# Routed attention in one block: slots, heavy attention and the light projection in eight pieces, with the null row added by POOL

## The chip, the cores and the metric

One NeuronCore of a Trainium2 chip runs the whole program. The metric is device time in microseconds, from the first to the last instruction with what lies around them. The engines are TensorE (PE, which loads weights as PEld and multiplies), VectorE (DVE), ScalarE (ACT), GpSimd (POOL) and SyncE (SP, whose queue issues most transfers).

## The reference

Two layers run one after the other on `x` of 2 x 1024 tokens of 128 numbers. All arithmetic is float32. Layer 0 is an attention with a relative bias and a mixture of experts; neither is touched. Layer 1 is an attention that adds a light and a heavy branch, and a feed-forward layer whose weights and activations are rounded to a four-bit grid. The attention, cut to what matters here:

```python
def _forward(x, ...):
    light_out = _light_attn(x, ln_gamma, ln_beta, light_qkv_w, light_out_w)   # windows of 64, 8 heads, ends in out @ out_w
    idx_q, sc_q, rt_q = _route(x, q_route_tok, NQ)          # 20 rounds of coordinate descent, then the top 128 of 1024
    idx_kv, sc_kv, rt_kv = _route(x, kv_route_tok, NKV)
    heavy_out = _heavy_attn(rt_q, rt_kv, sc_kv, heavy_gamma, heavy_q_w, heavy_kv_w,
                            heavy_null_kv, heavy_out_w, rope_q, rope_k)       # RMS norm, rotation, 128 queries on 129 keys
    heavy_out = heavy_out * sc_q[..., None]
    out = jnp.broadcast_to(null_q_token, x.shape)
    out = out.at[jnp.arange(b)[:, None], idx_q].set(heavy_out)
    return light_out + out
```

So each token gets the light branch's row and, on top, either the heavy branch's row (128 tokens of a batch) or the null row.

## The kernel before

The program is a sequence of blocks. In a block each engine has an instruction list of its own, written out by hand, and semaphores order the engines; between two blocks all engines meet. There is no planner: the order in the code is the order on the engine.

The blocks that matter, in their order:

- `window_attention` (the window stage) does the light branch up to its output heads in `S.OTL`. It runs 32 steps, each for two heads and two tiles of 128 tokens. PE makes scores, DVE masks them, ACT takes exponentials, DVE inverts the sums, POOL scales the probabilities (L721), PE turns them and multiplies with v. Into the first 16 steps the rounds of the routing's descent are woven: PE sums (L793), ACT takes a logarithm, DVE computes `cd_neg_a` (L870), `cd_m` (L872) and `cd_w` (L873), and ACT takes the next exponential `cd_e` (L945). From step 17 on DVE chooses the best 128 tokens of each of four rows (two batches, queries and keys), eight a round (L880, L883).
- `route_slots` gives each chosen token a slot number: threshold (L1179), running sum (L1180) and product (L1181) on DVE, then PE turns the four rows of 1024 into columns (L1164, L1165), and DVE compares them with 1 to 128 into one-hot matrices `picks` (L1186). Beside it PE projects the light branch's heads with `light_wo` in four groups of four tiles, each tile with one more product of four rows (L1158) that adds the null row to tokens that no query slot took; DVE adds each group to `S.X` (L1194). The slot numbers also go out to memory and come back broadcast, for the one-hot matrix `slotT` (L1199), with which the heavy rows are put back into their places later.
- `routed_attention` rounds the feed-forward weights (`Fp4Weights.vector` on DVE, L1488 to L1496, and `Fp4Weights.gpsimd` on POOL, L1550 and L1552), which stands first in DVE's list, and does the heavy branch: the gather by `picks` (L1282), copies (L1420), RMS norm (L1422 to L1428), projections (L1300, L1302) and rotation on DVE (L1440 to L1446) and v (L1458) batch by batch, transposes (L1313), scores (L1323), softmax on DVE (L1467 to L1478, which ends with `p_ready`), output, and `heavy` (L1482).
- `normalize` with `Combine` beside it puts the heavy rows back (L994), adds them to `S.X` and normalises; `fp4_ffn` follows.

In the light projection a matmul of 128 x 128 by 128 in float32 shows as two instructions.

Of the kernel before, what the change touches and what calls it, by code (L numbers as in the profile page):

```python
# [4 lines left out]
FP32 = mybir.dt.float32  # L5
# [635 lines left out]
def window_attention(nc, S):  # L641
# [21 lines left out]
    FIRST_CHOICE = len(DESCENT) + 1  # L663
    CHOICE = {FIRST_CHOICE + n: n for n in range(R.ROUNDS) if FIRST_CHOICE + n < STEPS}
    with ExitStack() as held:
# [29 lines left out]
        @block.sync  # L695
        def _(sp):
            sp.wait_ge(R.scored, 1)
# [305 lines left out]
class Route:  # L1003
# [5 lines left out]
    def __init__(self, nc, held):  # L1009
# [22 lines left out]
        self.qkv_in = sem("light_qkv_in")  # L1032
        self.edges_zeroed = sem("light_edges_zeroed")
# [65 lines left out]
def route_slots(nc, S, a):  # L1099
    R = S.route  # L1100
    ROWS = R.ROWS
    sem = nc.alloc_semaphore
    hops, chain, iota_ready, ranked = R.hops, sem("slots_chain"), sem("iota_ready"), sem("ranked")
    columns_ready, places_in, unchosen_ready = sem("columns_ready"), sem("places_in"), sem("unchosen_ready")
    null_in, null_ready, light_ready, light_added = sem("null_in"), sem("null_rows_ready"), sem("light_out_ready"), sem("light_added")
    last_left = R.left[:, R.ROUNDS % 2, :]
    with ExitStack() as held:
        chosen = held.enter_context(nc.sbuf_tensor("chosen4", [ROWS, SEQ], FP32))
        ones4 = held.enter_context(nc.sbuf_tensor("ones4", [ROWS, SEQ], FP32))
        place = held.enter_context(nc.sbuf_tensor("place4", [ROWS, SEQ], FP32))  # L1110
        slot4 = held.enter_context(nc.sbuf_tensor("slot4", [ROWS, SEQ], FP32))
        gain = held.enter_context(nc.sbuf_tensor("gain4", [ROWS, 2, SEQ], FP32))
        col = held.enter_context(nc.sbuf_tensor("slot_col", [P, TPB, 2, ROWS], FP32))
        slot_rows = held.enter_context(nc.sbuf_tensor("slot_rows", [P, BATCH, SEQ], FP32))
        number = held.enter_context(nc.sbuf_tensor("slot_number", [P, SLOTS], FP32))
        slot_of_p = held.enter_context(nc.sbuf_tensor("slot_of_p", [P, 1], FP32))
        unchosen = held.enter_context(nc.sbuf_tensor("unchosen", [ROWS, SEQ], FP32))
        null_row = held.enter_context(nc.sbuf_tensor("null_row", [ROWS, DIM], FP32))
        null_rows = held.enter_context(nc.sbuf_tensor("null_rows", [ROWS, BATCH, DIM], FP32))
        light_ps = held.enter_context(nc.psum_tensor("light_ps", [P, TILES // 4, BANK], FP32))  # L1120
        col_ps = held.enter_context(nc.psum_tensor("col_ps", [P, TPB, 2, ROWS], FP32))
        block = held.enter_context(nc.Block())
        @block.sync
        def _(sp):
            sp.dma_start(null_row[:, :], a["L1_attn_null_q_token"].partition_broadcast(ROWS)).then_inc(null_in, 16)
            for b in range(BATCH):
                sp.dma_start(S.src[:, b * TPB:(b + 1) * TPB, DIM:DIM + 2 * ROPE],
                             a["rope_table"].rearrange("(i p) n -> p i n", p=P)).then_inc(places_in, 16)
            sp.wait_ge(ranked, 1)
            sp.dma_start(S.rank_dram, slot4[:, :]).then_inc(hops, 16)  # L1130
            sp.wait_ge(hops, R.RANK_OUT)
            for b in range(BATCH):
                sp.dma_start(slot_rows[:, b, :], S.rank_dram[b, :].partition_broadcast(P)).then_inc(hops, 16)
            sp.wait_ge(places_in, 32)
        @block.gpsimd
        def _(pool):
            pool.memset(ones4[:, :], 1.0).then_inc(iota_ready, 1)
            pool.iota(number[:, :], pattern=[[1, SLOTS]], base=1, channel_multiplier=0,
                      allow_small_or_imprecise_dtypes=True).then_inc(iota_ready, 1)
            pool.iota(slot_of_p[:, :], pattern=[[1, 1]], base=1, channel_multiplier=1,  # L1140
                      allow_small_or_imprecise_dtypes=True).then_inc(iota_ready, 1)
            pool.wait_ge(null_in, 16)
            pool.affine_select(out=null_rows[:, :, :], in_=null_row[:, None, :].broadcast_to([ROWS, BATCH, DIM]),
# [3 lines left out]
        def _(pe):  # L1147
            def project_light(g):
                for i in range(4 * g, 4 * g + 4):
# [5 lines left out]
                    if i == 0:  # L1155
                        pe.wait_ge(null_ready, 1)
                        pe.wait_ge(unchosen_ready, 1)
# [695 lines left out]
```

## Time and profile before

| what | us |
|---|---|
| median of 3 runs | 1400.63 (1399.11 to 1401.09) |
| the profiled execution, its own time | 1385.5 |
| its span, first to last instruction | 1383.8 |
| PE busy in the span | 1209.6 (87%) |
| DVE busy | 975.0 (70%) |
| ACT busy | 650.9 (47%) |
| POOL busy | 592.5 (43%) |

The profile is of one execution, so stretches and durations below are its own, counted from its first instruction. Busy shares are averages over stages with different limits. A group gives instructions of one line, engine and operation; a row in order of time gives start, duration, engine, line and, in brackets, the idle time ahead of it and what ended that. The granted clock of PE is given as a share of its full 2.4 GHz.

### The profile page before, as it was taken

How to read it: one execution, taken by the hardware profiler on the slowest of the kernel's cores; microseconds unless marked ns; L12 is line 12 of the kernel's file. 1: busy time of each engine (PE TensorE's matmuls, PEld its weight loads, DVE VectorE, ACT ScalarE, POOL GpSimd, SP SyncE). 2: the span in 40 equal slices, each digit the busy share in tenths (PEclk: the TensorE clock that was granted, in tenths of full speed). 3: DMA queues.
4: the chain of work that ended last, by engine and by line, in shares of the span. 5: the costliest groups of instructions: out<-in, count | busy, mean ns of one | idle time of the engine just before them, and what ended most of it. 6: DMA issues, size and time to landing. Idle time of an engine off the chain costs nothing. (4 is left out here: it accounts for less than half of the span.)

```text
span 1383.8 us, 20925 instructions
## 1 busy us (share of the span) xinstructions
PE 1209.6 (87%) x7037; PEld 725.7 (52%) x7037; DVE 975.0 (70%) x2159; ACT 650.9 (47%) x1290; POOL 592.5 (43%) x344
## 2 busy tenths in 40 slices
PE   5899999999999989999985899996799987966465
PEld 2344554555545545455543566663477666845344
DVE  4887887878878878788882544447477787264896
ACT  3665656665655646566560222222577772002221
POOL 1776676676667656676770000000133332020143
PEclk9999999999999999999997799997899996576697
DMA  5468667675676766756663000001000001010000
GB/s 165 116 147 211 148 148 196 148 204 147 151 197 146 193 148 151 201 145 147 152 147 86 23 23 12 23 12 31 2 2 1 3 1 47 9 37 1 1 8 23
DMA packets 73607, 129.87 MB, mean 94 GB/s; under 512 B 22556, under 2 KB 37856, under 8 KB 73456
## 3 DMA queue, kind: packets, MB, share of 16 engines
q1 hardware_dynamic: 69186, 115.63, 33.3%
q10 hardware_dynamic: 4320, 12.98, 3.1%
q8 instruction: 54, 0.88, 0.3%
q14 instruction: 47, 0.39, 0.1%
HBM read 26.64 MB, written 1.23 MB: 20 GB/s over the span
## 5 line engine op out<-in xcount | busy, mean ns | idle before, releaser
L431 POOL TENSOR_TENSOR probs<-probs,row_inv 128x1024 f32<-128x1024 f32 x256 | 479.3, 1893 | 213.6 <-DVE row_inv L385 213.6
L439 ACT ACTIVATE probs<-probs,neg_max 128x1024 f32<-128x1024 f32 x256 | 293.6, 1148 | 268.9 <-DVE neg_max L381 268.8
L381 DVE CUSTOM_DVE_ANT_0 probs<-scores,bias_table 128x1024 f32<-128x1024 f32 x256 | 301.3, 1212 | 31.4 <-PE scores L271 29.6
L337 PE MATMUL out_ps<-probsT,v 128*64 128x256 f32 x2048 | 256.0, 393 | 28.0 <-issue 21.1
L271 PE MATMUL scores<-kT,qT 64*128 64x512 f32 x1024 | 254.4, 615 | 12.7 <-DVE neg_max L381 12.5
L391 DVE STREAM_TRANSPOSE flat<-probs 128x1024 f32<-128x1024 f32 x192 | 234.0, 1231 | 27.2 <-DMA probsT<-flat 27.1
L337 PEld LDWEIGHTS out_ps<-probsT,v 128*64 128x64 f32 x2048 | 141.3, 139 | 178.7 <-issue 104.6
L271 PEld LDWEIGHTS scores<-kT,qT 64*128 64x128 f32 x1024 | 88.2, 186 | 130.5 <-issue 74.3
L548 PE MATMUL hidden_ps<-XT,w 128*128 128x512 f32 x256 | 118.4, 605 | 0.6 <-DVE hidden L618 0.6
L721 POOL TENSOR_TENSOR l_probs_n<-l_probs,l_inv 128x1024 f32<-128x1024 f32 x32 | 60.5, 1892 | 112.6 <-DVE l_inv L847 112.6
L1068 POOL MEMSET XLT<- 128x64 f32 x4 | 0.4, 151 | 233.3 <-POOLq L115 233.3
L385 DVE RECIPROCAL row_inv<-row_sums 128x1 f32<-128x1 f32 x256 | 39.3, 153 | 84.7 <-ACT probs L439 84.7
L580 ACT ACTIVATE silu<-hidden_ps 128x512 f32<-128x512 f32 x64 | 38.2, 597 | 129.0 <-PE hidden_ps L548 129.0
L618 DVE TENSOR_TENSOR hidden<-silu,hidden_ps 128x512 f32<-128x512 f32 x64 | 44.0, 688 | 68.5 <-ACT silu L580 68.5
L548 PEld LDWEIGHTS hidden_ps<-XT,w 128*128 128x128 f32 x256 | 47.2, 195 | 48.6 <-issue 47.1
L322 PE MATMUL turned<-ident,probs 128*128 128x128 f32 x512 | 70.0, 280 | 0.9 <-POOL probs L431 0.9
L558 PEld LDWEIGHTS y_ps<-w2s,hidden 128*128 128x128 f32 x512 | 60.7, 192 | 18.6 <-DVE hidden L618 18.1
L322 PEld LDWEIGHTS turned<-ident,probs 128*128 128x128 f32 x512 | 55.0, 141 | 26.9 <-issue 20.8
L293 PE MATMUL proj<-XT,w_qkv 128*128 128x512 f32 x120 | 65.7, 630 | 1.4 <-ACT kT L462 0.7
L1724 POOL TENSOR_TENSOR f_rounded_y<-f_rounded_y,f_magic 128x704 f32<-128x704 f32 (+1 forms) x12 | 18.5, 1538 | 112.8 <-DVE f_rounded_y L1496 112.8
L446 ACT ACTIVATE probsT<-turned 128x1024 f32<-128x1024 f32 x64 | 64.4, 1007 | 0.0
L558 PE MATMUL y_ps<-w2s,hidden 128*128 128x128 f32 x512 | 62.5, 275 | 1.4 <-DVE hidden L618 1.4
(267 smaller groups left out, 1602.8 us busy)
## 6 DMA issues: line engine op xcount, KB each, us to landing
probsT<-flat SPq DMA_DIRECT2D x1024, 96.0 KB, 2.1
bias_table<-bias_vec ACTq DMA_DIRECT2D x12, 960.0 KB, 9.3
bias_table<-bias_vec SPq DMA_DIRECT2D x4, 960.0 KB, 7.8
w<-in_L_ffn_w SPq DMA_DIRECT2D x16, 128.0 KB, 2.1
X<-in_L_attn_x SPq DMA_DIRECT2D x2, 512.0 KB, 5.3
w2s<-in_L_ffn_w SPq DMA_DIRECT2D x8, 128.0 KB, 2.2
slot_rows<-rank_dram SPq DMA_DIRECT2D x2, 512.0 KB
out<-X SPq DMA_DIRECT2D x4, 256.0 KB, 2.3
```

Source lines behind the costliest of these rows:

```text
L271: last = pe.matmul(scores[:, h, half * BANK:(half + 1) * BANK], qT[h * DH:(h + 1) * DH, b, t * P:(t + 1) * P], kT[h * DH:(h + 1) * DH, b, ...
L293: pe.matmul(product(u, n), W[:, parity, which, :], tokens, start=True, stop=True).then_inc(projected, 1)
L322: last = pe.transpose(turned[:, kb * P:(kb + 1) * P], probs[:, m % RING, 0, kb * P:(kb + 1) * P], S.ident[:, :])
L337: last = pe.matmul(out_ps[h * DH:(h + 1) * DH, cols], v[:, b, kb, h * DH:(h + 1) * DH], probsT[:, slot, :, 2 * h:2 * h + 2, kb * BLOCK:(kb ...
L381: dve.tensor_tensor_reduce(probs[:, m % RING, h, :], scores[:, h, :], table[:, parity, h, t * P:t * P + SEQ], -1.0, 3e38, ALU.add, ALU.min ...
L391: dve.transpose(flat[:, G % FLAT_RING, :, 2 * h + s - 1, :].rearrange("p q (k j) -> p q k j", j=BLOCK), probs[:, m % RING, h, :].rearrange ...
L431: pool.tensor_tensor(probs[:, m % RING, h, :], probs[:, m % RING, h, :], inv[:, m % RING, h:h + 1].broadcast_to([P, SEQ]), ALU.mult).then_ ...
L439: act.activation(probs[:, m % RING, h, :], probs[:, m % RING, h, :], ACT.Exp, bias=neg_max[:, m % RING, h:h + 1], scale=-1.0, accum_out=su ...
L446: act.activation(probsT[:, G % GROUP_RING, :, s, :].rearrange("p q (k j) -> p k q j", j=BLOCK), turned[:, :].rearrange("p (k q j) -> p k q ...
L548: last = pe.matmul(hidden_ps[:, half, n, :], w13[:, parity, n, half * P:(half + 1) * P], S.XT[:, c * BANK:(c + 1) * BANK], start=True, sto ...
L558: last = pe.matmul(y_ps[:, j % 2, t * P:(t + 1) * P], hidden[:, j % 2, half, t * P:(t + 1) * P], w2s[:, parity, half, :], start=half == 0, ...
L721: pool.tensor_tensor(probs_n[:, s % RING, :, :, :].rearrange("p h t k -> p (h t) k"), probs[:, s % RING, :, :, :].rearrange("p h t k -> p ...
```

## The change

`route_slots` is gone. Its slot work stands at the head of `routed_attention`; its preparations (ones, the two iotas, the rope table, the null row, and the gain rows) move into the window stage, the arithmetic among them to POOL. The four-row products are gone: POOL adds the null row to all of `S.X` in four operations between its scalings of the window stage, and `heavy` has the null row subtracted. The light projection is eight pieces of two tiles on one PSUM bank, put between the steps of PE's list; DVE adds a group after every second piece. The gather waits for `picks` row by row. The squares of the norm move from DVE to ACT. The rounding of the feed-forward weights moves behind the softmax in DVE's list, in front of `heavy`, and its loads behind the other weights in SP's list; its wide work space lies in `S.XT`. The line comparing `slotT` stands there too.

The diff, cut to its core:

```diff
 def window_attention
+    NULL_PARTS = {4 * n + 2: n for n in range(4)}
         def _(sp):
+            sp.dma_start(R.null_row[:, :], a["L1_attn_null_q_token"].partition_broadcast(P)).then_inc(R.extras_in, 16)
+            for b in range(BATCH):
+                sp.dma_start(S.src[:, b * TPB:(b + 1) * TPB, DIM:DIM + 2 * ROPE], a["rope_table"]...).then_inc(R.extras_in, 16)
         def _(pool):
+            pool.memset(R.ones4[:, :], 1.0).then_inc(R.made_on_pool, 1)
...
+            pool.wait_ge(R.extras_in, 48)
             for s in range(STEPS):
+                if s in NULL_PARTS:
+                    rows = S.X[:, 4 * NULL_PARTS[s]:4 * NULL_PARTS[s] + 4, :]
+                    pool.tensor_tensor(rows, rows, R.null_row[:, None, :].broadcast_to([P, 4, DIM]), ALU.add).then_inc(R.null_added, 1)
+                if s == FIRST_CHOICE + 2:
+                    pool.wait_ge(R.hops, R.SCORE_IN)
+                    pool.wait_ge(R.made_on_pool, 3)
+                    pool.tensor_tensor(R.gain4[:, :], R.ones4[:, :], R.score4[:, :], ALU.subtract).then_inc(R.made_on_pool, 1)
+                if s == FIRST_CHOICE + 3:
+                    pool.wait_ge(R.made_on_pool, 4)
+                    pool.tensor_tensor(R.gain4[:, :], R.gain4[:, :], R.score4[:, :], ALU.add).then_inc(R.made_on_pool, 1)
                 pool.wait_ge(inverted, s + 1)
-def route_slots(nc, S, a):
...
 def routed_attention
         def _(sp):
-            S.fp4_weights.sync(sp)
             sp.dma_start(kvw[:, :, :], ...)
...
+            S.fp4_weights.sync(sp)
+            sp.wait_ge(ranked, 1)
+            sp.dma_start(S.rank_dram, slot4[:, :]).then_inc(hops, 16)
...
         def _(pe):
+            def light(piece):
+                g = piece // 2
+                if piece == 0:
+                    pe.wait_ge(R.wo_in, 16)
+                if piece % 2 == 0 and g > 0:
+                    pe.wait_ge(light_added, g)
+                for i in range(2 * piece, 2 * piece + 2):
+                    for pair in range(L1_PAIRS):
+                        last = pe.matmul(ps[:, LIGHT_BANK, (i % 4) * P:(i % 4 + 1) * P], S.OTL[:, pair, i * P:(i + 1) * P],
+                                         R.light_wo[:, pair, :], start=pair == 0, stop=pair == L1_PAIRS - 1)
+                if piece % 2 == 1:
+                    last.then_inc(light_ready, 1)
+            pe.wait_ge(R.made_on_pool, 5)
+            turn_columns(R.gain4, gain_cols)
+            light(0)
+            pe.wait_ge(ranked, 1)
+            turn_columns(slot4, slot_cols)
+            light(1)
+            pe.wait_ge(R.extras_in, 48)
+            pe.wait_ge(gains_placed, 1)
             for row in range(ROWS):
+                pe.wait_ge(picks_made, row + 1)
...
             last.then_inc(kvw_turned, 1)
+            light(2)
+            light(3)
             pe.wait_ge(normed, ROWS)
...
                 last.then_inc(k_ready, 1)
+                light(4 + 2 * b)
+                light(5 + 2 * b)
...
         def _(act):
+            for row in range(ROWS):
+                act.wait_ge(got_copied, row + 1)
+                act.activation(sq[:, row, :], got[:, row, 0:DIM], ACT.Square, accum_out=ssq[:, row:row + 1]).then_inc(squared, 1)
+            act.wait_ge(squared, ROWS)
+            act.activation(norm[:, :], ssq[:, :], ACT.Sqrt).then_inc(rooted, 1)
             act.wait_ge(kvw_turned, 1)
...
         def _(dve):
-            S.fp4_weights.vector(dve)
+            link(dve.tensor_scalar(chosen[:, :], last_left, 0.0, None, ALU.is_lt))
...
+            add_light(0)
             for row in range(ROWS):
                 dve.wait_ge(picked, row + 1)
+                dve.tensor_copy(got[:, row, :], ps[:, row, 0:GATHER_W]).then_inc(got_copied, 1)
...
+            add_light(1)
...
                 ins.then_inc(v_done, 1)
+                add_light(2 + b)
...
                                   ALU.mult).then_inc(p_ready, 1)
+            dve.wait_ge(hops, R.RANK_IN)
+            for b in range(BATCH):
+                dve.tensor_scalar(S.slotT[:, b, :], S.slotT[:, b, :], R.slot_of_p[:, :], None, ALU.is_equal)
+            S.fp4_weights.vector(dve)
             for b in range(BATCH):
                 dve.wait_ge(y_ready, b + 1)
-                dve.tensor_scalar(S.heavy[:, b, :], ..., ALU.mult).then_inc(y_done, 1)
+                dve.scalar_tensor_tensor(S.heavy[:, b, :], ..., R.null_row[:, :], ALU.mult, ALU.subtract).then_inc(y_done, 1)
```

## Rows read from the trace of the kernel before

**Rows 1.** Stretches: from:to, length, busy time (count) of PE, PEld, DVE, ACT, POOL, granted clock.

```profile
1161.70:1207.30 45.60, 45.35 (x176) 38.27 (x176) 15.03 (x18) 0.00 (x0) 2.08 (x4) 0.50 0.13 36
1207.30:1214.10 6.80, 5.79 (x18) 5.82 (x19) 1.95 (x3) 0.00 (x0) 0.00 (x0) 0.50 0.70 181
1214.10:1222.00 7.90, 7.90 (x50) 7.88 (x49) 7.62 (x10) 0.00 (x0) 4.09 (x3) 0.99 0.27 46
1232.40:1241.40 9.00, 5.49 (x6) 1.87 (x7) 5.30 (x15) 0.00 (x0) 0.00 (x0) 0.68 0.00 0
1284.20:1288.20 4.00, 3.81 (x32) 3.65 (x32) 2.63 (x12) 1.49 (x2) 0.00 (x0) 1.00 0.01 4
```

**Rows 2.** Groups by line, 1161 to 1208: busy us, mean ns of one | idle before.

```profile
L1153 PE MATMUL light_ps<-light_wo,OTL 128*128 128x128 f32 x128 | 33.2, 441 | 3.4 <-PEq L665 3.4
L1158 PE MATMUL light_ps<-null_rows,unchosen 4*128 4x128 f32 x32 | 12.7, 497 | 0.2 <-POOL null_rows L1143 0.2
L1186 DVE TENSOR_TENSOR picks<-slot_number,slot_col 128x1024 f32<-128x1024 f32 x4 | 4.6, 1220 | 0.0
```

**Rows 3.** In order of time, `route_slots`: start, duration, engine, line.

```profile
1161.75 2.05 PE L1153 MATMUL light_ps<-light_wo,OTL 128*128 128x128 f32 x8 [3.37 <-PEq L665]
...
1164.39 0.67 DVE L1179 TENSOR_SCALAR chosen<-left 4x1024 f32<-4x1024 f32 x1
...
1167.41 1.21 DVE L1181 TENSOR_TENSOR slot<-place,chosen 4x1024 f32<-4x1024 f32 x1
...
1172.53 0.23 PEld L1164 LDWEIGHTS col_ps<-ident,slot 4*128 4x128 f32 x1
...
1174.31 0.24 PE L1165 MATMUL col_ps<-ident,gain 4*128 4x4 f32 x1
```

**Rows 4.** In order of time, from the gather to the norm.

```profile
1208.32 13.66 PE L1282 MATMUL h_ps<-gathered_from,picks 128*128 128x194 f32 x64 [1.04 <-PEq L1107]
...
1225.68 1.15 DVE L1420 COPY h_got<-h_ps 128x194 f32<-128x194 f32 x4
...
1229.59 0.87 DVE L1428 TENSOR_SCALAR h_xs<-h_got,h_rnorm 128x128 f32<-128x128 f32 x4
```

**Rows 5.** In order of time, from the first projection to the second `heavy`.

```profile
1232.41 2.08 PE L1300 MATMUL h_ps<-h_qw,h_xsT 128*128 128x512 f32 x2 [0.78 <-ACT h_xsT L1372]
...
1248.48 1.06 PE L1313 MATMUL h_ps<-ident,h_qk 128*128 128x128 f32 x8 [1.69 <-DVE h_qk L1446]
...
1250.81 1.68 PE L1323 MATMUL h_ps<-h_kT,h_qT 64*128 64x129 f32 x16 [1.27 <-ACT h_kT L1377]
...
1269.72 1.23 DVE L1478 TENSOR_TENSOR h_p<-h_e,h_inv 128x1032 f32<-128x1032 f32 x1
...
1283.62 0.35 DVE L1482 TENSOR_SCALAR heavy<-h_ps,h_got 128x128 f32<-128x128 f32 x1 [2.35 <-PE h_ps L1351]
```

**Rows 6.** In order of time: the weight rounding's first operation on DVE, its last on POOL.

```profile
1212.80 1.22 DVE L1488 TENSOR_REDUCE fw_small<-f_wraw 88x64 f32<-88x1024 f32 x1 [4.80 <-DMA f_wdraw<-in_L_ffn_w_down]
...
1226.84 0.79 POOL L1552 TENSOR_TENSOR f_wdq<-fw_handed,fw_scale 128x352 f32<-128x352 f32 x1
```

**Rows 7.** The page's costliest groups, whole span: busy us, mean ns | idle before.

```profile
L548 PE MATMUL hidden_ps<-XT,w 128*128 128x512 f32 x256 | 118.4, 605 | 0.6 <-DVE hidden L618 0.6
L721 POOL TENSOR_TENSOR l_probs_n<-l_probs,l_inv 128x1024 f32<-128x1024 f32 x32 | 60.5, 1892 | 112.6 <-DVE l_inv L847 112.6
```

**Rows 8.** In order of time, DVE: the comparison for `slotT`.

```profile
1186.10 1.41 DVE L1199 TENSOR_SCALAR slotT<-slot_rows,slot_of_p 128x1024 f32<-128x1024 f32 x2
```

**Rows 9.** In order of time, the window stage's descent, at its start and later.

```profile
996.01 3.74 POOL L721 TENSOR_TENSOR l_probs_n<-l_probs,l_inv 128x1024 f32<-128x1024 f32 x2 [16.81 <-DVE l_inv L847]
...
998.21 1.59 DVE L873 TENSOR_SCALAR cd_w<-s,cd_neg_a,cd_m 128x32 f32<-128x32 f32 x1
...
1012.71 0.30 DVE L873 TENSOR_SCALAR cd_w<-s,cd_neg_a,cd_m 128x32 f32<-128x32 f32 x1
1013.04 0.23 ACT L945 ACTIVATE cd_e<-cd_w 128x32 f32<-128x32 f32 x1 [1.11 <-DVE cd_w L873]
```

More of the change, by code:

```diff
@@ L1097, in scalar, with routed_attention @@
         act.wait_ge(self.gb_in, 32)
[L1099 removed]
+def routed_attention(nc, S, a):
     R = S.route
[L1101 to L1143, printed above, removed]
[L1144 to L1201 removed]
@@ L1203, in routed_attention @@
-def routed_attention(nc, S, a):
+    last_left, spare_left = R.left[:, R.ROUNDS % 2, :], R.left[:, (R.ROUNDS + 1) % 2, :]
     ROWS, KEYS = 4, SLOTS + 1
@@ L1249, in routed_attention @@
         oT = held.enter_context(nc.sbuf_tensor("h_oT", [P, L1_PAIRS, P], FP32))
-        S.fp4_weights.work_space(nc, held)
+        S.fp4_weights.work_space(nc, held, S.XT[:, :].rearrange("p (n c) -> p n c", n=2))
         ps = held.enter_context(nc.psum_tensor("h_ps", [P, 8, BANK], FP32))
+        slot_cols, gain_cols = [ps[:, bank, 0:TPB * ROWS].rearrange("p (t r) -> p t r", r=ROWS) for bank in (6, 5)]
+        LIGHT_BANK = 7
         block = held.enter_context(nc.Block())
@@ L1279, in _, with turn_columns @@
         def _(pe):
+            def light(piece):
[10 more added lines that the diff above has]
+                    last.then_inc(light_ready, 1)
+            def turn_columns(rows, cols):
+                for t in range(TPB):
+                    last = pe.transpose(cols[:, t, :], rows[:, t * P:(t + 1) * P], S.ident[0:ROWS, 0:ROWS])
+                last.then_inc(columns_turned, 1)
+            pe.wait_ge(R.made_on_pool, 5)
[6 more added lines that the diff above has]
+            pe.wait_ge(gains_placed, 1)
             for row in range(ROWS):
+                pe.wait_ge(picks_made, row + 1)
                 for t in range(TPB):
@@ L1329, in turn_probs @@
                     pe.wait_ge(p_copied, 3 * b)
+                else:
+                    pe.wait_ge(light_added, 4)
                 for h in range(L1_HEADS):
@@ L1364, in _ @@
         def _(act):
+            for row in range(ROWS):
+                act.wait_ge(got_copied, row + 1)
+                act.activation(sq[:, row, :], got[:, row, 0:DIM], ACT.Square,
+                               accum_out=ssq[:, row:row + 1]).then_inc(squared, 1)
+            act.wait_ge(squared, ROWS)
+            act.activation(norm[:, :], ssq[:, :], ACT.Sqrt).then_inc(rooted, 1)
             act.wait_ge(kvw_turned, 1)
@@ L1368, in _ @@
                                ACT.Copy).then_inc(kvw_copied, 1)
-            act.wait_ge(squared, 1)
-            act.activation(norm[:, :], ssq[:, :], ACT.Sqrt).then_inc(rooted, 1)
+            act.wait_ge(w_in, 160)
             act.wait_ge(xs_turned, 1)
@@ L1510, in __init__, with work_space @@
         self.down = held.enter_context(nc.sbuf_tensor("f_wdq", [P, self.inner], FP32))
-    def work_space(self, nc, held):
+    def work_space(self, nc, held, wide):
         self.gate_up_raw = held.enter_context(nc.sbuf_tensor("f_wraw", [self.rows, 2, self.WB, DIM], FP32))
@@ L1515, in work_space @@
         widths = (2 * self.WB * DIM, self.inner)
-        self.wide = held.enter_context(nc.sbuf_tensor("fw_wide", [P, 2, widths[0]], FP32))
+        self.wide = wide
         self.small = held.enter_context(nc.sbuf_tensor("fw_small", [P, 2, widths[0] // 16], FP32))
```

119 lines of the change are left out of this document (52 added, 67 removed).

## The prediction

> **What bounds the kernel now.** I read the table of stretches first, then the groups by line of the stage that the change dissolves, then the order of time from there to the last normalisation. The stretch 1161.7 to 1207.3 is the block `route_slots`: TensorE (PE) is busy for 45.35 of 45.60 us, at a granted clock of 0.50, the lower of its two levels (1.2 GHz), from end to end [rows 1]. The groups say with what: 128 instructions of the light projection and 32 of the four-row product with the null row [rows 2]. PE sets this stage's end; VectorE (DVE) works 15 us in it and mostly waits.
>
> From 1208.3 on, in `routed_attention`, nothing is full. Each step waits for the one before on another engine, so the length of that chain is the time. Two things in it are not the attention's own: the gather is done at 1221.98, but DVE takes its result up at 1225.68, because it is in the weight rounding from 1212.80 on [rows 4, 6]; and PE, waiting, falls back to the lower clock, so that the projections of the first batch run at 0.68 on average [rows 1].
>
> The two blocks together last from PE's first light product at 1161.75 to the second `heavy` row at 1283.97 (1283.62 and 0.35): 122.2 us [rows 3, 5]. I rebuild this stretch for the new order of work.
>
> **Start to gather.** PE turns the gain columns (8 transposes; before, 16 took 1172.53 to 1174.55, so 1.0 us), does light piece 0, turns the slot columns (1.0) and does piece 1 [rows 3]. A piece is 8 products, 16 instructions. At the low clock 8 instructions took 2.05 us, so a piece takes 4.1 [rows 3]. The sum is 10.3 us with the gaps. The 32 null instructions, 0.7 us in each of 16 tiles, are gone [rows 2]. DVE is ahead of PE: threshold, scan and product took 4.2 us (1164.39 to 1168.62) [rows 3] and start at once, as the iotas they waited for are made a stage earlier; the slot columns are turned at 6.1 us, the first of four `picks` (4.6 us together [rows 2]) is ready at 7.6. Gather starts at 10.3.
>
> **Gather.** 64 instructions took 13.66 us, of which the first 5.8 at 0.50, the rest at 0.99 [rows 1, 4]. By the counts (18 in 5.8 us, then some 47 until its end [rows 1]) one takes 0.34 us low and 0.168 high; all high 10.8, all low 21.8. I don't know where the clock rises now. Between 0 and 5.8 us into the gather gives 10.8 to 13.7; I take 12.6.
>
> **Gather to scores (from its end, G).** PE turns the kv weights (8 transposes at the high clock: 1.06 [rows 5]) and does pieces 2 and 3. At the high clock 32 such instructions took 3.8 us [rows 1], so PE is free at G + 4.9. The norm is ready earlier: one copy (0.3 of the 1.15 for four [rows 4]), then at most the 3.6 us that the way from the last copy (1226.83) to the last `xs` (1230.46) took before [rows 4], with the squares now on ScalarE (ACT): G + 4.0, or less. So PE's light pieces are late next here, by 0.9 us, and a table load that ACT may need for its root is covered by them; without that cover it would count in full. Turning and copying `xs` took 1.95 us to the first projection (1230.46 to 1232.41) [rows 4, 5]; with the transposes at the high clock some 1.4, so G + 6.3.
>
> A batch then has two sides. DVE: one projection (0.93 us at the high clock, 118.4 us for 128 wide products [rows 7]) and 5.3 us of its own work [rows 1], some 6.4 us with gaps. PE: three projections 2.8, two pieces 3.8: 6.6. They are level, so pieces 4 and 5 hide behind DVE's rotation; a batch takes 6.65 instead of the 9.0 from 1232.4 to 1241.4 [rows 1]. In the second batch pieces 6 and 7 stand in front of the transposes of q and k, which before began inside it; so they are paid. Two rounds of transposing and copying, 2.3 us each (1248.48 to 1250.81 [rows 5]), follow. Scores start at G + 6.3 + 13.3 + 4.6 = G + 24.2.
>
> **Scores to end.** From there to the second `p_ready` nothing is edited: 1250.81 to 1270.95, 20.15 us [rows 5]. Then DVE has the comparisons for `slotT` (1.41 [rows 8]) and the whole rounding, 12.9 us (1212.80 to 1225.68), and POOL's last two operations reach 1.95 us further, to 1227.63 [rows 4, 6]. That is 16.3, or 16.0 since POOL's diagonal of null values no longer stands in the middle. Before, 13.0 us led from `p_ready` to the end (1270.95 to 1283.97 [rows 5]). PE's own tail still takes those 13 or so, so the rounding is not free here: it is the bound, 3 us late. The two `heavy` rows keep their 0.35.
>
> Sum: 10.3 + 12.6 + 24.2 + 20.15 + 16.0 = 83.2, against 122.2: **39.0 us less**. PE rests longer ahead of the last normalisation, whose 32 instructions ran at 1.00 [rows 1]; its first four products at the low clock cost 1.1 us more, half likely: 0.5.
>
> **The window stage pays.** POOL gets four row additions of 128x512 and two 4x1024 operations. The latter fit into its idle time (112.6 us over 32 scalings of 1.89 [rows 7]). The former follow a scaling at once, and that is bad. At 996.01 two scalings ran back to back, 3.74 us; DVE's `cd_w` at L873 began at 998.21, after the first, and ended at 999.80, with the second: 1.59 us instead of 0.30 [rows 9]. ACT waits for `cd_w` in each step of the descent, 1.11 us in the row [rows 9], so the delay goes into the step. An addition is not in the trace. 0.79 us for 352 columns and 1.87 for 1024 [rows 6, 9] give 1.05 to 1.15 as an estimate. Undisturbed, `cd_w` ends some 0.6 after the scaling: it began 0.33 after the first one's end at 997.88, and takes 0.30 [rows 9]. So a delay is some 0.55. The first addition comes after 999.75, when `cd_w` is done; three count: 1.7 us, at least 0, at most four whole additions, 4.6.
> The Trainium skill (SBUF — State Buffer, "SBUF: two separate sides") says that a GpSimd operation and a VectorE operation in a two-port mode, or with two SBUF inputs, exclude each other for the whole instruction. The row of 1.59 us agrees; by the rule alone, with DVE held for all of each addition, the price would be that 4.6.
>
> **At nothing.** The rope and null-row transfers move to the head of the window stage, where POOL waits 16.81 us anyway ahead of its first scaling [rows 9]; they cost only what they land later than that. The weight transfers now start with the block, 10 us ahead of their first reader; the rounding's weights and the rank rows stand behind them in SP's queue, with readers some 65 us away. ACT's squares and the light additions on DVE lie beside PE's pieces.
> **Added waits.** POOL waits at the head of its loop for those transfers, with all scalings behind it, and PE's transposes behind them. PE waits with pieces 2, 4 and 6 for the light addition that empties its one bank, and all of PE's work is behind that. By the times above addition 0 is done ahead of the gather's second row, 1 at G + 5.6 for G + 9.1, 2 at G + 13.6 for G + 15.7: each with room. The wait for the fourth, ahead of the first turned probabilities, ends in front of the scores.
>
> Net: 39.0 - 0.5 - 1.7 = 36.8 less. The profiled execution took 1385.5 us (span 1383.8), 15.1 under the median of the runs; I carry the difference over as it is: 1400.6 - 36.8 = **1364 us**.
>
> **Rivals.**
> 1. *The clock rises at the start.* Were it up in piece 0 already, piece 1 takes 1.9, the columns half, the gather 10.8: some 4.5 us less, 1359. For it: the stream no longer has a four-row product in each tile. Against it: PE was never idle from 1161.75 to 1207.3 and stayed at 0.50 [rows 1]. The Trainium skill (TensorE: Matmul & The Clock Gate, "What's actually happening") has throttling as the default and sustained activity as what releases it; by that rule this rival should win, and this trace's 45 us at 0.50 do not bear it out. 12 in 100.
> 2. *The clock falls back after the gather.* Then a batch is 5.5 for projections (PE's busy time in 1232.4 to 1241.4 [rows 1]) and 8.2 for pieces: 13.7 instead of 6.65. One batch gives 1371 (7 in 100), both with their transposes 1380 (5).
> 3. *The pieces hide nothing*, since DVE's rotation starts later than I think: pieces 4 and 5 are paid too, 3.8 us: 1368 (5).
> 4. *The clock never rises* in the block: gather 21.8, G to scores 45.8 (turning kv 2.0, pieces 8.2, `xs` 1.95, two batches of 13.7, 6.3 for the turns of q and k at twice the time), scores 1.4 more: 115 instead of 83, so 1396, nearly all lost (3). The gather that raised it before speaks against that.
> 5. *Slower:* the row additions. They decide from 12 us each on the descent's path (37 over three); at 14 the kernel takes about 1405. A POOL scaling of twice their columns takes 1.87 [rows 9]; 2 in 100.
>
> **Numbers.** The forecast has 66 in 100, its own range 1360 to 1368 (gather 10.8 to 13.7, additions 0 to 4.6, tail 1 either way). With rivals 1, 3 and a single batch of 2, 1358 to 1373 holds more than 8 in 10. About 0.2% is what a measurement of this kernel can tell from no change. Faster by more than that: all but rival 5 and half of rival 4, less a little for what I overlook: 0.95. Within it 0.03, slower 0.02.
>
> **What would show it.** In the new profile: PE without an idle stretch from the block's start to the second batch; L1153's products at 4.1 us a piece before the gather and 1.9 after it; the granted clock near 1.00 between gather and scores; DVE's rounding as the last work ahead of the last normalisation, some 3 us behind PE; three steps of the window stage longer by half a microsecond. Wrong would be: a low clock in pieces 2 to 7, DVE held in more steps of the window stage than these, or another wait in front of the gather.

## The result, and the profile after

The changed kernel takes 1354.95 us (median of four runs, 1345.61 to 1361.01) against 1399.97 of the kernel before (four, 1399.11 to 1401.09): a ratio of 0.967 [0.962, 0.973], 45 us faster. The forecast was 1364, the range 1358 to 1373: the direction held, but the time lies 9 us under the forecast and 3 under its range. The profile after is of the execution of 1345.61.

The rebuilt block in the profile after, PE in order of time (start, duration, engine, line; in brackets the idle time ahead and what ended it), the answer to [rows 3 to 5]:

```profile
1166.25 0.98 PE L1231 MATMUL h_ps<-ident,gain 4*128 4x4 f32 x8 [3.37 <-PEq L666]
1167.16 3.74 PE L1225 MATMUL h_ps<-light_wo,OTL 128*128 128x128 f32 x16
1170.83 0.66 PE L1231 MATMUL h_ps<-ident,slot 4*128 4x4 f32 x8
1171.41 2.05 PE L1225 MATMUL h_ps<-light_wo,OTL 128*128 128x128 f32 x16
1173.30 10.70 PE L1244 MATMUL h_ps<-gathered_from,picks 128*128 128x194 f32 x64
1183.84 1.03 PE L1249 MATMUL h_ps<-ident,h_kvw 128*128 128x128 f32 x8
1184.71 3.74 PE L1225 MATMUL h_ps<-light_wo,OTL 128*128 128x128 f32 x32
...
1192.42 3.73 PE L1225 MATMUL h_ps<-light_wo,OTL 128*128 128x128 f32 x32
1196.49 1.10 PE L1265 MATMUL h_ps<-h_qw,h_xsT 128*128 128x512 f32 x2 [0.34 <-DVE h_v L1451]
...
1199.14 3.73 PE L1225 MATMUL h_ps<-light_wo,OTL 128*128 128x128 f32 x32
```

And by stretches (length, busy time of each engine, granted clock, DMA share and GB/s), the answer to [rows 1]:

```profile
1166.20:1170.80 4.60, 4.55 (x24) 4.41 (x24) 4.34 (x5) 0.00 (x0) 0.00 (x0) 0.51 0.63 186
1170.80:1183.90 13.10, 13.10 (x90) 13.03 (x90) 6.41 (x9) 1.21 (x6) 1.17 (x1) 1.00 0.51 139
1183.90:1207.30 23.40, 19.70 (x137) 16.02 (x135) 14.21 (x42) 5.80 (x12) 0.00 (x0) 1.00 0.00 1
1214.00:1230.00 16.00, 11.54 (x47) 9.31 (x48) 9.34 (x15) 2.88 (x5) 0.00 (x0) 0.50 0.00 0
1243.50:1250.00 6.50, 6.49 (x32) 6.36 (x32) 4.23 (x22) 1.67 (x3) 0.00 (x0) 0.56 0.01 3
```

Piece 0 starts at the lower level, like the light projection before [rows 3], but at its end the clock rises (0.51 on average from 1166.20 to 1170.80): piece 1 takes 2.05 us where piece 0 took 3.74, the gather runs at 1.00 throughout, and so does everything up to the scores. PE has no idle time ahead of the second batch but 0.88 us, and 0.34 at its start.

The end of the block, DVE and POOL, and the first products behind it, the answer to [rows 5, 6, 8]:

```profile
1226.26 1.23 DVE L1472 TENSOR_TENSOR h_p<-h_e,h_inv 128x1032 f32<-128x1032 f32 x1
...
1228.74 1.21 DVE L1486 TENSOR_REDUCE fw_small<-f_wraw 88x64 f32<-88x1024 f32 x1
...
1235.40 2.01 DVE L1488 TENSOR_SCALAR fw_scale<-fw_small 128x22 f32<-128x22 f32 x1
...
1237.77 1.65 DVE L1490 TENSOR_SCALAR fw_small<-fw_small 128x22 f32<-128x22 f32 x1
...
1240.77 0.53 DVE L1494 TENSOR_TENSOR fw_handed<-XT,fw_handed 128x352 f32<-128x352 f32 x1
1241.21 0.60 DVE L1480 SCALAR_TENSOR_TENSOR heavy<-h_ps,h_got,null_row 128x128 f32<-128x128 f32 x2
```
```profile
1237.46 1.93 POOL L1550 TENSOR_TENSOR f_wq<-fw_handed,fw_scale 88x1024 f32<-88x1024 f32 x1
...
1242.38 0.78 POOL L1550 TENSOR_TENSOR f_wdq<-fw_handed,fw_scale 128x352 f32<-128x352 f32 x1
```
```profile
1238.97 1.16 PE L1320 MATMUL h_ps<-h_wo,h_oT 128*128 128x128 f32 x8 [0.69 <-ACT h_oT L1375]
1243.51 6.54 PE L1016 MATMUL c_ps<-heavy,slotT 128*128 128x128 f32 x32 [3.38 <-PEq L1145]
```

The rounding ends behind PE (1240.13), POOL's last step ends at 1243.16, and the 32 products of the last normalisation, which ran at 1.00 before [rows 1], run at 0.56 and take 6.54 us. The smaller weight's scale at 1235.40 takes 2.01 us and ends with POOL's operation that began at 1235.02 (2.35 long); the one at 1237.77 takes 1.65 and ends with POOL's next. Where POOL was idle, in the run rounding_split below, each took 0.18, so 3.3 us of the rounding on DVE are spent waiting for POOL. The Trainium skill (SBUF — State Buffer, "SBUF: two separate sides") has a GpSimd operation and a VectorE operation in a two-port mode exclude each other for a whole instruction; these two rows agree.

POOL in the window stage, the answer to [rows 9]:

```profile
1001.46 1.26 POOL L731 TENSOR_TENSOR X<-X,null_row 128x512 f32<-128x512 f32 x1
1006.64 1.89 POOL L743 TENSOR_TENSOR l_probs_n<-l_probs,l_inv 128x1024 f32<-128x1024 f32 x1 [3.91 <-DVE l_inv L869]
...
1027.73 1.89 POOL L743 TENSOR_TENSOR l_probs_n<-l_probs,l_inv 128x1024 f32<-128x1024 f32 x1 [2.65 <-DVE l_inv L869]
...
1048.82 1.89 POOL L743 TENSOR_TENSOR l_probs_n<-l_probs,l_inv 128x1024 f32<-128x1024 f32 x1 [2.65 <-DVE l_inv L869]
...
1069.92 1.89 POOL L743 TENSOR_TENSOR l_probs_n<-l_probs,l_inv 128x1024 f32<-128x1024 f32 x1 [2.65 <-DVE l_inv L869]
```

Four profiles of the kernel before and three of the changed one, all but one of each taken later, by stage (lengths in us; "gather" is up to PE's next product, which starts some 0.15 ahead of the gather's last end; "behind" is from the last normalisation's first product to the feed-forward's first):

| | before | after |
|---|---|---|
| first operation of the window stage, at | 976.1, 980.7, 984.6, 981.8 | 977.5, 982.3, 979.5 |
| window stage | 185.7, 185.4, 187.1, 185.4 | 188.8, 190.2, 188.8 |
| block start to gather | 46.6 each | 7.1 each |
| gather | 13.5, 13.4, 13.5, 13.4 | 10.5 each |
| gather's end to scores | 29.0 to 29.3 | 23.5 each |
| scores to next block | 33.5, 36.1, 34.4, 36.2 | 36.2 each |
| the block | 122.5, 125.1, 123.4, 125.5 | 77.3 each |
| behind | 14.5, 15.4, 15.4, 15.4 | 15.4 each |

The block after is the same to 0.03 us in each profile. The runs scatter because of what lies ahead of the window stage, which the change does not touch: over all sixteen profiles of this study it began between 972.6 and 989.2 us.

### The profile page after: what moved, and what is told of

The parts are those of the page before. It is cut to its first block and busy times, and to the rows that moved or that the text cites. A ratio compares the mean times of both kernels' runs of the same rounds, so it can differ in the third digit from the quotient of the medians.

```text
span 1343.9 us, 20863 instructions
## 1 busy us (share of the span) xinstructions
PE 1177.3 (88%) x7005; PEld 704.4 (52%) x7005; DVE 969.7 (72%) x2154; ACT 652.3 (49%) x1298; POOL 600.7 (45%) x349
## 3 DMA queue, kind: packets, MB, share of 16 engines
q1 hardware_dynamic: 69322, 115.69, 34.4%
## 5 line engine op out<-in xcount | busy, mean ns | idle before, releaser
L271 PE MATMUL scores<-kT,qT 64*128 64x512 f32 x1024 | 254.4, 615 | 12.8 <-DVE neg_max L381 12.6
L861 DVE CUSTOM_DVE_ANT_0 l_neg<-l_scores,l_masks 128x256 f32<-128x256 f32 x128 | 46.5, 420 | 24.0 <-PE l_scores L759 24.0
```

The costliest lines, as they stand in the source:

```text
L271: last = pe.matmul(scores[:, h, half * BANK:(half + 1) * BANK], qT[h * DH:(h + 1) * DH, b, t * P:(t + 1) * P], kT[h * DH:(h + 1) * DH, b, ...
```

## The experiments

The diffs in this section are shortened to what matters.

**What held the clock down.** My forecast had the light pieces at 0.50 ahead of the gather, as the light projection had been. The rival: the four-row products of the null row had held it there. First the kernel before without them (it leaves the null row out of its result).

```diff
-   pe.matmul(dst, ..., stop=False)   # four pairs
-   last = pe.matmul(dst, unchosen[:, t * P:(t + 1) * P], null_rows[:, b, :], start=False, stop=True)
+   last = pe.matmul(dst, ..., stop=pair == L1_PAIRS - 1)
```

> The kernel before without the 16 four-row products of the null row in its light projection (the null row is then missing from the light attention's output; all else is as before). Theory A: these products kept TensorE at the lower clock. Then the stage falls from 45.6 to 18 to 24 us with the granted clock rising to 1.00 within it, and the gather behind it runs at the upper level from its start (10.8 instead of 13.7): 24 to 30 us less in all. Rival: the 128-column stream stays at 0.50 without them; then only their own time goes, 11.5 to 12.7 us, and the gather is as before.

Measured: 1363.62 us (1358.62 to 1367.65) against 1392.19; 0.979 [0.975, 0.984]. The stretches, light projection and then gather:

```profile
1158.00:1163.00 5.00, 4.83 (x23) 4.54 (x24) 3.75 (x4) 0.00 (x0) 2.05 (x4) 0.55 0.51 109
1163.00:1168.00 5.00, 3.19 (x35) 2.99 (x34) 3.69 (x5) 0.00 (x0) 0.00 (x0) 1.00 0.08 20
1168.00:1178.20 10.20, 10.12 (x91) 9.93 (x89) 7.45 (x12) 0.00 (x0) 0.00 (x0) 1.00 0.29 96
1179.10:1189.80 10.70, 10.63 (x65) 10.64 (x66) 5.88 (x8) 0.00 (x0) 1.11 (x1) 1.00 0.63 149
```

From the block's start to the gather it takes 21.2 us instead of 46.6, and the gather 10.6. Theory A, and 28.6 us: more than half of what the change gains. What the gather wins does not come through here: the weight rounding still holds DVE until 17.4 us behind the gather's start, as in the kernel before, and gather to scores takes 32.0 us instead of 29.0 to 29.3.

Then the same products with 128 rows, to see whether it is the rows or the number of products:

```diff
-   unchosen: [ROWS, SEQ],  null_rows: [ROWS, BATCH, DIM]
+   unchosen: [P, SEQ],     null_rows: [P, BATCH, DIM]     # zeros below the four rows
```

> The kernel before with the null row's products over 128 rows instead of four: the two operands are padded with zeros, so the same sums come out. The number of products is that of the kernel before. Theory A: it is the few rows that kept the clock at the lower level; with 128 rows it rises within the light projection as it did with the products left out (20.1 us there), and the stage takes 22 to 27 us. Rival: it is any product that mostly adds zeros, or the fifth product of a tile whatever its rows; then the stage stays at 0.50 and takes 45 to 47 us.

```profile
1178.63 0.80 PE L1161 MATMUL light_ps<-null_rows,unchosen 128*128 128x128 f32 x2 [1.32 <-POOL null_rows L1146]
...
1181.35 1.91 PE L1156 MATMUL light_ps<-light_wo,OTL 128*128 128x128 f32 x8
...
1183.42 1.06 PE L1156 MATMUL light_ps<-light_wo,OTL 128*128 128x128 f32 x8
...
1193.63 1.06 PE L1156 MATMUL light_ps<-light_wo,OTL 128*128 128x128 f32 x8
```

The light projection takes 24.1 us (1175.26 to 1199.38), though it has all 16 products and 1.3 us of waiting for the padding; block start to gather is 25.2 us instead of 46.6, and the kernel takes 1379.84 us in its one run, against 1397.68 of the kernel before beside it. The eight instructions of a tile's own products go from 1.91 to 1.06 us at 1183.42, and stay there. Theory A: the low clock went with the four rows, not with the number of products nor with adding zeros.

And the reverse, four-row products put into the changed kernel:

```diff
+   last = pe.matmul(dst, R.gain4[:, (i % TPB) * P:(i % TPB + 1) * P], zero4[:, :], start=False, stop=True)
```

> The changed kernel with a four-row product put back behind each tile of the light projection (four rows of gains by four rows of zeros, so the sums stay as they are), 16 in all. Theory A: the four-row products hold TensorE at the lower clock. Then pieces 0 and 1 take 5.6 each at 0.50, the gather begins low as in the kernel before (13.7), and pieces 2 to 7 keep the lower clock or lose it again (5.6 instead of 1.9 each, of which four are not hidden): 10 to 25 us longer than the changed kernel. Rival: the order of work sets the clock, not these products; then the clock is as in the changed kernel and 32 instructions at 0.35 or less hide in part: at most 6 us longer.

Measured: 1362.94 us (1356.14 to 1371.91); 0.978 [0.971, 0.984] of before. In the profile:

```profile
1171.60:1184.10 12.50, 12.50 (x56) 10.94 (x56) 9.59 (x10) 0.00 (x0) 0.99 (x2) 0.50 0.48 130
1184.10:1190.00 5.90, 5.90 (x20) 5.85 (x20) 0.97 (x3) 0.00 (x0) 0.00 (x0) 0.52 0.50 178
1190.00:1197.50 7.50, 7.50 (x47) 7.49 (x46) 0.81 (x3) 1.22 (x6) 0.00 (x0) 1.00 0.01 2
1197.50:1223.00 25.50, 24.61 (x147) 18.62 (x144) 13.71 (x41) 3.56 (x7) 0.00 (x0) 1.00 0.00 1
```

The clock stays low in pieces 0 and 1 and rises in the gather, as in the kernel before; the block takes 92.9 us, 15.6 more than the changed kernel's. But pieces 2 to 7 keep the upper level with their four-row products among them: here they did not bring it down, they only went with its staying down. That half of theory A fell.

**What the order of work won.** All eight pieces ahead of the gather:

```diff
-   light(1) ... light(2); light(3) ... light(4 + 2 * b); light(5 + 2 * b)
+   for piece in range(1, 8): light(piece)      # ahead of the gather
```

> The changed kernel with all eight light pieces ahead of the gather (two to seven moved from between the attention's steps). Theory A: pieces 4 and 5 were hidden behind VectorE's rotation and 2 and 3 but for 0.5 us behind the norm, 6 and 7 were paid where they stood. At the upper clock six pieces ahead of the gather cost 11.2 us, and three waits for the one bank about 0.9 each; 4.2 come back behind the gather: some 9 to 10 us longer, 86 to 87 us from the block's start to the last normalisation. Rival: nothing was hidden, and the block stays within 3 us of 77.3; or TensorE, idle behind the gather, falls to the lower clock, and it is over 12 us longer.

```profile
1188.57 5.47 PE L1225 MATMUL h_ps<-light_wo,OTL 128*128 128x128 f32 x32 [4.02 <-DVE X L1393]
1194.82 3.84 PE L1225 MATMUL h_ps<-light_wo,OTL 128*128 128x128 f32 x32 [0.78 <-DVE X L1393]
...
1217.62 0.66 PE L1254 MATMUL h_ps<-ident,h_xs 128*128 128x128 f32 x4 [2.93 <-DVE h_xs L1418]
1219.16 1.80 PE L1264 MATMUL h_ps<-h_qw,h_xsT 128*128 128x512 f32 x2 [0.89 <-issue]
...
1227.17 2.04 PE L1264 MATMUL h_ps<-h_qw,h_xsT 128*128 128x512 f32 x2 [3.50 <-DVE h_v L1448]
```

1374.78 us in its one run; the block takes 96.4 us, 19.1 more. The first wait for the bank is 4.02 us, since the light addition that empties it stands behind DVE's comparisons for `picks`, and the light group behind that wait runs at the lower level in part (5.47 us instead of 3.74). So the gather starts 18.8 later, where theory A had 13.9. And nothing comes back behind it: gather to scores takes 23.9 us without any piece and 23.5 with six, since PE, idle for 2.93 us, does its projections at the lower clock. Taken together the six pieces there cost nothing, for they keep the clock up; pieces 6 and 7 by themselves do cost, 2.8 us, as the run named better shows below. The rival that has it over 12 us was right in the size and in what happens behind the gather; the 4.9 us more ahead of it stood in neither.

**What moving the rounding won.** The rounding back ahead of the copies:

```diff
+   S.fp4_weights.vector(dve)        # ahead of the copies of the gather's result
-   S.fp4_weights.vector(dve)        # behind slotT
```

> The changed kernel with the weight rounding at its old place, ahead of the copies of the gather's result. Theory A: moving it won what VectorE held the gather's result up for, less what it costs at the end. Its 12.6 us start behind the first light addition, about when the gather starts, and end some 3 us after the gather; the way from the turn of the kv weights to the scores grows by 3 to 6 us from 23.5, TensorE's last product ends where it did, 33 to 34 us behind the scores, and the tail loses its 2.5 to 3.4 us of waiting behind TensorE: 0 to 4 us longer in all. Rival: TensorE rests in that wait and falls to the lower clock as it did in the kernel before; then the first batch's projections take twice the time and it is 6 to 12 us longer.

```profile
1200.58 1.11 PE L1255 MATMUL h_ps<-ident,h_xs 128*128 128x128 f32 x4 [7.16 <-DVE h_xs L1421]
1202.58 2.04 PE L1265 MATMUL h_ps<-h_qw,h_xsT 128*128 128x512 f32 x2 [0.88 <-issue]
```

1358.31 us in its one run. PE waits 7.16 us for `xs` and does the next projections at the lower level (2.04 us instead of 1.10). Gather to scores takes 32.9 us instead of 23.5; the tail gets 0.7 behind PE again, the last normalisation's products 3.81. From the block's start to the feed-forward it is 7.7 us longer, and the first projections take nearly twice the time: the rival. So the move won the hold on `xs` and the clock behind it, 9.4, and cost 1.7 at the end.

**What the row additions cost.** At steps 22, 24, 26 and 28 instead of 2, 6, 10 and 14:

```diff
-   NULL_PARTS = {4 * n + 2: n for n in range(4)}
+   NULL_PARTS = {FIRST_CHOICE + 5 + 2 * n: n for n in range(4)}
```

> The changed kernel with the four null-row additions moved from the steps 2, 6, 10 and 14 of the window stage, where VectorE works through the descent, to the steps 22, 24, 26 and 28 behind it. Theory A: in the descent three of them delay a step by 0.66 us each, and late ones hide in POOL's idle time as the two gain operations do; the window stage is 2.0 us shorter from its first memset to the block's start, and the kernel about 2 us. Rival: behind the descent the choice of tokens on VectorE is in the way instead, and as much or more is lost there: 0 to 3 us longer than the changed kernel.

And the changed kernel itself beside it:

> The changed kernel, unchanged, timed against the kernel before on one chip. Two profiles of the kernel before put the block's start at 1161.75 and 1166.07 us, two of the changed kernel at 1166.25 and 1172.50; from there to the last normalisation they took 122.5 and 122.3, and 77.26 and 77.29. Theory A: the gain is that of the blocks, 45.2, less 2.0 for three row additions, 2.7 for the last normalisation's products at the lower clock and 1 to 2 at the end of the window stage: 38 to 40 us, a ratio of 0.971 to 0.973; the 45 us between the first two medians were chance in how the runs fell. Rival: a gain ahead of the block or behind it that the profiles do not show: 44 us or more, 0.968 or less.

Late, the window stage takes 185.5 us; 1349.62 us (1347.14 to 1354.04), 0.964 [0.962, 0.967], beside 1353.48 (1347.64 to 1357.59), 0.968 [0.965, 0.970], for the changed kernel in the same comparison. The gain by the medians is 3.9 us; the intervals just overlap. In the profile after, three additions of 1.26 us delay a step by 0.66 us each (the scalings behind them start 21.09 apart, four steps, where undisturbed steps of 5.11 make 20.44): 2.0, theory A. The rest lies in the last steps, in the clock of PE's last products there. Before and after:

```profile
1157.29 1.09 PE L787 MATMUL l_out_ps<-l_probsT,l_v 128*64 128x128 f32 x16 [1.11 <-ACT l_probsT L925]
```
```profile
1160.90 1.97 PE L809 MATMUL l_out_ps<-l_probsT,l_v 128*64 128x128 f32 x16 [1.11 <-ACT l_probsT L947]
```

This product took 1.97 us in six of the seven profiles with early additions, and 1.09 in the nine others. From POOL's last scaling to the block's start it is 12.5 us in the six, 9.6 in the seventh and 11.1 to 11.3 in the nine. So the seventh, with the same three delays, has a window stage of 186.2 us, the six 188.8 to 190.4, the nine 185.3 to 187.1. Whether the early additions cause the lower clock there, and how, is open. As for the whole gain, 44.2 us: theory A's 38 to 40 was too low, and the rival's number came. But from the window stage to the feed-forward the profiles take 325.2 us before and 281.9 after on average, 43.3 less, so no hidden gain is needed: theory A had the block of the kernel before at 122.3 to 122.5, where the later profiles have 123.4 to 125.5.

**The basis of the forecast.** The kernel before, profiled again, and the changed one.

> The kernel before, unchanged, for a second profile. The profiled execution took 1385.5 us and the three others 1399.1 to 1401.1; this run is to show in which stage the 14 us lie. Theory A: the stages behind the light projection. If the gather stays at the lower clock throughout, it takes 21.8 instead of 13.7 us, and the first batch's projections and the last normalisation add up to some 6 more; the light projection itself again takes 45.6 us at 0.50. Theory B: the long row attention ahead of 880 us, spread evenly; then each stage behind it is as long as in the first profile, and 1160 us (where the slots begin) lies some 14 us later.

> The changed kernel, unchanged, for a second profile. Its runs lie between 1345.6 and 1361.0 us, and the first profile was of the shortest. Theory A: the joint block differs, through the clock of its light pieces and its gather: 77.3 us in the first profile (piece 1 at the upper level, gather 10.7), 83 to 88 in one of the longer runs (pieces 0 and 1 at the lower level, 4.1 each, gather 12.6 to 21.8). Theory B: the block is 77 us again and the difference lies ahead of it or behind it.

> The kernel before, unchanged, for a third profile. The forecast carried the 15.1 us by which the timed runs lay over the first profiled execution as being outside the stretch that the change rebuilds. Theory A: part of it was inside: from the block's start to the feed-forward's first transposes the first profile took 137.0 us and the second 140.5, since the clock rises at other points of the last output products and the last normalisation; a third one takes 139 to 141. Rival: 137.0 is the rule, the second profile an exception, and all of the scatter lies ahead of the window stage, which began at 976 and 981 us.

> The kernel before, unchanged, for a fourth profile, on the same grounds as the third: 139 to 141 us from the block's start to the feed-forward's first transposes by theory A, 137.0 by the rival. Both expect the window stage's first operation on POOL between 972 and 990 us, where the ten other profiles of both kernels have it.

They took 1393.34, 1351.93, 1396.59 and 1394.85 us. From the block's start to the feed-forward the kernel before takes 137.0, 140.5, 138.8 and 140.8 us. The second profile's last output product and last normalisation, as against [rows 1] with 3.81:

```profile
1288.42 2.07 PE L1351 MATMUL h_ps<-h_wo,h_oT 128*128 128x128 f32 x8 [0.69 <-ACT h_oT L1401]
1291.20 6.49 PE L994 MATMUL c_ps<-heavy,slotT 128*128 128x128 f32 x32 [0.71 <-PEq L1217]
```

So theory A of the last two runs, with 138.8 a little short: the execution that the forecast was made from had the upper clock in the last normalisation, and the others had not. Most of the scatter is ahead of the window stage all the same: it begins 4.6, 8.5 and 5.7 us later than in the first profile, most of that (3.8, 8.3 and 6.3) already there at the end of layer 0's attention. For the first run that is theory B in the place, but not in saying that every stage behind is as long as before; its theory A, a gather at the lower clock throughout, is out (13.4 to 13.5 us); only the last normalisation at the lower clock came of it. For the changed kernel theory B holds: its block takes 77.3 us again.

**A better version.** First, the smaller weight's rounding and the comparisons for `slotT` in DVE's idle time ahead of the second scores.

```diff
+   S.fp4_weights.vector(dve, [0]); compare_slots()   # down weights first, ahead of the second scores
-   compare_slots(); S.fp4_weights.vector(dve)
+   S.fp4_weights.vector(dve, [1])
```

> The changed kernel with the rounding of the smaller weight and the slot comparisons in VectorE's idle 5.3 us ahead of the second scores, nothing else moved. Theory A: the tail was 2.4 to 3.4 us longer than TensorE's because of the rounding behind the probabilities; it now ends 0.7 us behind TensorE's last product, and the 32 products of the last normalisation take 3.8 us instead of 6.5 since TensorE hardly rests ahead of them. The second scores start as before. Rival: POOL's two operations and the comparisons hold VectorE ahead of the second scores' reduction by 1 us or more, and the gain is under 1.5 us.

The block takes 74.6 us instead of 77.3, the products behind it 3.81 (one run, 1349.87). The comparisons are held by POOL, 2.08 us instead of 1.41, and end 0.27 us before DVE can take up the second scores; theory A, but for its reason that the shorter rest keeps the products fast, as the profile above has 6.49 behind the same rest of 0.71. Then, with the late additions, pieces 6 and 7 moved behind the first scores:

> Three edits of the changed kernel together: the row additions at steps 22 to 28; light pieces 6 and 7 behind the first scores, where TensorE waits 6.65 us for the probabilities, with their addition in VectorE's wait for the exponential; and the rounding of the smaller weight and the slot comparisons in VectorE's idle 5.3 us ahead of the second scores. Theory A: the pieces were paid in full ahead of the transposes (3.7 us), the tail ends with TensorE instead of the rounding and POOL (2.4 us), and the additions cost 2.0: about 8 us less than the changed kernel, and up to 2.7 more if the last normalisation's products run at the upper level (3.8 instead of 6.5 us). Rival: with the pieces gone from it, the way from second batch to scores gets TensorE's lower clock, the addition of piece 7 delays the softmax by 0.5, and POOL's two operations hold VectorE by their 1.7 us: at most 3 us less.

1350.25 us (1342.47 to 1356.6), 0.966 [0.963, 0.969]: no better than late additions alone. Without pieces 6 and 7 gather to scores takes 20.7 us instead of 23.5. But the pieces run at the lower clock behind the scores, and DVE waits 3.05 us for them in the middle of the softmax:

```profile
1206.80 5.81 PE L1225 MATMUL h_ps<-light_wo,OTL 128*128 128x128 f32 x32
```
```profile
1212.65 0.69 DVE L1399 TENSOR_TENSOR X<-X,h_ps 128x512 f32<-128x512 f32 x1 [3.05 <-PE h_ps L1225]
```

So the addition goes behind the first probabilities, and PE waits for it ahead of its ninth transpose:

> As the run named better, but the addition of pieces 6 and 7 stands on VectorE behind the first probabilities (TensorE waits for it only ahead of the ninth transpose), and the slot comparisons stand in VectorE's idle time ahead of the first scores. In better the two pieces ran at the lower clock behind the scores (5.81 us), their addition held the softmax, and the 2.8 us won ahead of the scores were lost again behind them. Theory: from the block's start to the last normalisation 72 to 73 us instead of 77.3, its products in 3.8 instead of 6.5, the window stage at 185.4: with the late additions about 12 us less than the changed kernel by the profile. Rival: the clock in the tail is at 0.50 anyway and something else is late next, TensorE's own tail: 75 us or more, as in better.

```profile
1215.77 5.87 PE L1225 MATMUL h_ps<-light_wo,OTL 128*128 128x128 f32 x32
1222.49 1.09 PE L1299 MATMUL h_ps<-ident,h_p 128*128 128x128 f32 x8 [0.85 <-DVE h_p L1485]
...
1245.99 3.81 PE L1016 MATMUL c_ps<-heavy,slotT 128*128 128x128 f32 x32 [0.71 <-PEq L1145]
```

The block takes 71.3 us. 1344.71 us (1339.86 to 1349.58), 0.962 [0.959, 0.966] of before. By the two ratios that is some 8 us ahead of the changed kernel (0.968 [0.965, 0.970]), though they come from two comparisons and their intervals just touch; the stages of the profiles, from the window stage to the feed-forward, give 10.7 (271.2 against 281.9). That it is faster than late additions alone (0.964 [0.962, 0.967]) the times do not show; the stages give 7.0 (271.2 against 278.1).

## Why the prediction missed, step by step

- **Start to gather**, forecast 10.3, measured 7.05. This step failed: the clock that I gave the light pieces. I let them keep 0.50 because PE had been busy at 0.50 for 45 us, and gave rival 1 12 in 100. The row I leaned on held the four-row products, which the change removes; the row could not speak for a stream without them. The runs without them (21.2 us to the gather instead of 46.6), with them padded (25.2) and with them put back (12.6 instead of 7.1) show it. The rule of the Trainium skill (TensorE: Matmul & The Clock Gate, "What's actually happening"), that the default is throttled and sustained activity releases it, would have rival 1 win. The trace agrees for the changed kernel (7.0 to 7.1 us in each profile); with the four-row products among them 45.35 busy microseconds of 45.60 released nothing.
- **Gather**, 12.6 against 10.7 (10.5 to PE's next product): the same step, as the clock was up at its start.
- **Gather to scores**, 24.2 against 23.5: close in its parts. Pieces 2 and 3 ended 0.5 us behind `xs` (forecast 0.9), a batch took 6.72 (6.65), 6 and 7 were paid (2.8 by the run named better). ACT needed its table load (1.28 us at 1184.86), and it was covered.
- **Scores to the second `p_ready`**: 20.15 and 20.14. **Tail**: 16.0 and 15.7, the rounding last, 3.0 us behind PE: as forecast.
- **Last normalisation**, 0.5 against 0.9 of the first profile. The products themselves lost 2.7, most of it hidden. But the rest that I charged this to is not shown as the cause: in the other three profiles of the kernel before the products take 5.8 to 6.5 us behind a rest of only 0.71, and against those the stretch behind is as long as after, 15.4 us. That the term came out near is luck.
- **Window stage**, 1.7 against 3.1. Three steps are delayed as forecast, by 0.66 for 0.55 (an addition took 1.26, not 1.05 to 1.15); what the last steps lost to the lower clock, 1.2, was not in the sum. The gain operations hid.
- **Net** between the first two profiles: 45.3 - 0.9 - 3.1 = 41.3, forecast 36.8.
- **"I carry the difference over as it is"** failed too. Of the 15.1 us some 3.3 lay in the stages that the change touches: the other three profiles take 325.9 to 326.3 us from the window stage to the feed-forward, the first 322.7. With 41.3 + 3.3 the forecast would have been 1356.

Of the rivals, 1 is what happened, with the rise at the end of piece 0; 2 and 4 are excluded (1.00 from piece 1 to the scores), 3 too: after pieces 4 and 5 PE still waits 0.34 us for DVE. 5's mechanism is there, at 0.66 us a step where 12 would decide.

## What to carry to other kernels

A stretch at the lower clock says something only of the mixture of instructions in it: when a change removes one kind, forecast the clock anew. Work put into an engine's waiting time pays twice where it keeps that engine's clock up, and a wait put in front of it costs twice. Take more than one profile before carrying the difference between a profile and the timed runs over: part of it may lie in the stages that are rebuilt.

## What the runs showed of the hardware

- Sixteen four-row products among 64 of 128 rows went with a granted clock of 0.50 over 45.60 us, of which PE was busy for 45.35. With these products padded to 128 rows, or left out, it rose within the light projection. Once it was up, twelve of them among the pieces and the projections did not lower it (25.5 us at 1.00).
- Idle for 2.93 us ahead of the turn of `xs` and for 0.89 behind it, PE fell to the lower level: the next projection took 1.80 us and, after 3.50 more of waiting, the second batch's 2.04, instead of 1.10. With light pieces in that place it kept 1.00.
- POOL's operations made two DVE scalar operations of 128x22 take 2.01 and 1.65 us instead of 0.18. The reciprocal of the same size between them, which began together with POOL's second operation, took 0.29, as where POOL was idle.
